# A two-layer graph network on one core: part of the node update moved beside layer 0, statistics in chunks, and a last stage in five chunks

**Profile.** The page is one execution under the profiler, slowest core; times in us unless marked ns, Lnnn a source line. Parts: engine busy times, 40 slices in busy tenths (PEclk is TensorE's granted clock), DMA queues, the critical chain, the costliest instruction groups (busy, mean ns, idle before and its releaser), DMA issues.

```text
span 8544.7 us, 114672 instructions
## 1 busy us (share of the span) xinstructions
PE 5246.7 (61%) x26549; PEld 4043.0 (47%) x26549; DVE 3572.5 (42%) x13889; ACT 1110.3 (13%) x1838; POOL 6182.4 (72%) x6510
## 2 busy tenths in 40 slices
PE   4888888888888888887844444444444444444444
PEld 3555656555555555555634333333333333333333
DVE  6344444333443443443444434333333333333336
ACT  2222222222222222222210000000000000000001
POOL 2777777777777777777657777777777777777773
PEclk9998989999889899998855555555555555555555
DMA  5332333333323333333332222222222222222222
GB/s 158 95 78 77 79 77 78 78 80 79 78 76 80 79 80 79 80 87 104 83 94 66 66 65 64 54 53 53 53 53 53 53 53 53 53 53 53 53 53 71
DMA packets 393173, 613.42 MB, mean 72 GB/s; under 512 B 171379, under 2 KB 248927, under 8 KB 392223
## 3 DMA queue, kind: packets, MB, share of 16 engines
q0 software_dynamic: 206336, 422.99, 19.2%
q1 hardware_dynamic: 186784, 189.85, 8.1%
HBM read 576.45 MB, written 35.92 MB: 72 GB/s over the span
## 4 chain that ended last, share of the span: by engine, by line
POOL 60%; issue 23%; PE 8%; DMA 5%; DVE 3%; POOLq 1%; SPq 1%; DVEq 0%; ACT 0%; ACTq 0%
POOL rows_ring L449 60%; PE bank L907 3%; DMA rows_ring<-p_table,idx 3%; PE bank L969 2%; DMA idx<-in_src_ring 1%; PE bank L966 1%; PE bank L904 1%; PE bank L1031 1%; POOLq L443 0%; DVE xq L629 0%; DVE acc L629 0%; POOLq L445 0%; DVE acc L614 0%; SPq L330 0%; DVE stat L597 0%
## 5 line engine op out<-in xcount | busy, mean ns | idle before, releaser
L449 POOL DMA_INDIRECT rows_ring<-p_table,idx x3224 | 3072.1, 953 | 1146.5 <-issue 1088.2
L780 DVE TENSOR_TENSOR acc<-acc,bank 128x128 f32 x6448 | 1833.5, 284 | 4837.8 <-PE bank L907 4827.0
L449 POOL DMA_INDIRECT rows_ring<-h_table,idx x3224 | 3057.3, 948 | 1026.4 <-issue 982.2
L907 PE MATMUL bank<-onehot,rows_ring 128*128 128x128 f32 x6448 | 1643.3, 435 | 2332.4 <-DMA rows_ring<-h_table,idx 2330.1
L907 PEld LDWEIGHTS bank<-onehot,rows_ring 128*128 128x128 f32 x6448 | 1412.3, 323 | 2563.2 <-issue 2363.4
L783 DVE TENSOR_SCALAR onehot<-iota,dloc,coef 128x128 f32<-128x128 f32 x6448 | 2336.7, 367 | 20.3 <-ACT coef L503 18.3
L907 PEld LDWEIGHTS bank<-wmat,work 128*128 128x128 f32 x7248 | 1097.6, 218 | 49.0 <-DVE acc L848 9.8
L907 PE MATMUL bank<-wmat,work 128*128 128x128 f32 x7248 | 1094.6, 302 | 12.0 <-DVE acc L848 10.4
L969 PE MATMUL bank<-work,we_sb 64*128 64x512 f32 x1612 | 985.1, 693 | 0.0
L907 PE MATMUL bank<-onehot,work 128*128 128x128 f32 x6448 | 941.6, 294 | 0.4 <-DVE onehot L783 0.2
L966 PE MATMUL bank<-ident,rows_ring 128*128 128x128 f32 x3224 | 546.7, 295 | 641.8 <-DMA rows_ring<-p_table,idx 636.4
(11 more groups left out here) (118 smaller groups left out, 837.3 us busy)
## 6 DMA issues: line engine op xcount, KB each, us to landing
work<-in_edge_t SPq DMA_DIRECT2D x403, 256.0 KB
rows_ring<-p_table,idx POOLq DMA_INDIRECT x3224
rows_ring<-h_table,idx POOLq DMA_INDIRECT x3224, 2.5
idx<-in_src_ring SPq DMA_DIRECT2D x404, 8.0 KB, 1.6
ht_rows<-rows_ring SPq DMA_DIRECT2D x25, 256.0 KB, 2.4
p_table<-rows_ring SPq DMA_DIRECT2D x25, 256.0 KB, 2.5
work<-ht_rows SPq DMA_DIRECT2D x25, 256.0 KB, 2.6
h_table<-work SPq DMA_DIRECT2D x25, 256.0 KB, 2.3
```

The lines of the kernel that those rows point to most:

```text
L449: pool.indirect_dma_start(out=rows_ring[:, 16 * h + G * k + j, :], out_offset=None, in_=table[:, :], in_offset=bass.IndirectOffsetOnAxis(a ...
L780: dve.tensor_tensor(win, win, ps_agg[k % 2][:, j * P:(j + 1) * P], ALU.add).then_inc(added, 1)
L907: ins = pe.matmul(tiles(dst)[t], left[t], right[t] if isinstance(right, list) else right, start=bias is None and n == 0, stop=n == len(pai ...
```

**Starting point.**

| what | value |
|---|---|
| time, median of 3 | 8546.06 us (8545.94 to 8547.5) |
| the profiled execution: time, span | 8546.5 us, 8544.7 us |
| busy share PE, DVE, ACT, POOL | 61%, 42%, 13%, 72% |
| chain of waits: POOL L449 (indirect DMAs) / issue | 60% / 23% of the span |
| L449 busy, gathers from h_table (layer 1), from p_table (layer 0) | 3057.3 us, 3072.1 us, x3224 each |
| last transfer of layer 0's chain lands, first gather of layer 1 starts | 4223.3 us, 4331.4 us |
| last transfer of layer 1 issued, span ends | 8370.0 us, 8544.7 us |

**Task.**

```python
h = relu(layernorm(x))                                    # 12500 nodes x 128
m = relu(concat(h[src], edge_attr) @ W_msg.T + b)         # 412500 edges
m = relu(m @ W_msg2.T + b2)
h_neigh = segment_sum(m, dst) / max(count, 1)
x = x + concat(h, h_neigh) @ W_apply.T + b_apply          # layer 0
h = relu(layernorm(x))
agg = unit(segment_sum(softmax_by_dst(edge_weight) * h[src], dst))
comb = unit(0.5 * (h @ W_self + b_self + agg @ W_nb + b_nb))
x = x + layernorm(comb) * gamma + beta                    # layer 1
```

**Change tried.** Layer 0 is run through `beside=layer0_and_pre` for 25 bodies from body PRE = 51 on. In each of them SyncE loads one batch of the transposed h (`ht_in`, a single buffer) and one batch of x (into `xq`) ahead of that body's index and edge loads, TensorE multiplies that batch with `wa1` after the body, and VectorE adds it to `xq`. Softmax steps now come every 4 bodies instead of every 8. Between the layers only the `wa2` product is left, taken from `acc` without ScalarE's copy. Row statistics and roots are computed for five chunks of batches (`CHUNKS1`), and ScalarE normalises (scale and bias per row) with Relu in the same instruction. The coefficients of layer 1 are staged in layer 0. After layer 1 the stage runs in five chunks (`CHUNKS2`): norms of one chunk beside the neighbour product of another, normalisation on ScalarE, gamma on GpSimd, and the final add on VectorE two chunks later.

The core of the diff (`edges0` is the rest of the old `loads0`, with its waits and loads unchanged; `pre_added` is the new semaphore):

```diff
+        def bodies(eng, body, between=(), beside=None):
 
 
 
             between = dict(between)
             body(0)
             at = 1
-            for stop in [*sorted(between), NBODY]:
+            for stop in [*sorted(between), PRE]:
                 if stop > at:
                     with eng.Fori(at, stop) as i:
                         body(i)
                 at = stop
                 if stop in between:
                     between[stop]()
+            beside = beside or body
+            beside(PRE)
+            with eng.Fori(PRE + 1, PRE + NBATCH - 1) as i:
+                beside(i)
+            beside(PRE + NBATCH - 1)
+            with eng.Fori(PRE + NBATCH, NBODY) as i:
+                body(i)
...
-        STRIDE = 8
+        CHUNKS1 = [range(0, 6), range(6, 12), range(12, 18), range(18, 23), range(23, NBATCH)]
+
+        CHUNKS2 = [range(0, 5), range(5, 11), range(11, 17), range(17, 22), range(22, NBATCH)]
+
+        def columns(arr, chunk):
+            return arr[:, chunk[0] * G:(chunk[-1] + 1) * G]
+
+        STRIDE = 4
         at_step = [1 + STRIDE * (n + 1) for n in range(11)]
 
+        PRE = at_step[-1] + 6
...
             def loads0(i):
+                c = i - PRE if isinstance(i, int) else None
+                if c is not None and 0 <= c < NBATCH:
+                    load_pre(c)
+                edges0(i)
+
+            def load_pre(c):
+                if later(c):
+                    sp.wait_ge(S["pre_added"], c)
+                sp.dma_start(ht_in, ht_rows[ds(c * P, P), :]).then_inc(S["ht_loaded"], 16)
+                if not isinstance(c, int) or c < NBATCH - 1:
+                    sp.dma_start(xq[:, ds(c * G, G), :], table_rows(x, c)).then_inc(S["x_reloaded"], 16)
+                else:
+                    sp.dma_start(xq[:, NTF - 1, :], x[(NTF - 1) * P:NTF * P, :]).then_inc(S["x_reloaded"], 16)
+                    sp.dma_start(xq[0:NREST, NTF, :], x[NTF * P:N, :]).then_inc(S["x_reloaded"], 16)
+
+            def edges0(i):
                 for h in range(2):
                     half = 2 * i + h
                     if later(i):
...
-            for stop, what in ((2, load_soft), (at_step[-1] + 1, lambda: store_scalars(1)), (at_step[-1] + 5, reload_x), (NBODY, lambda: loads0(NBODY))):
+            def reuse_x():
+                sp.wait_ge(S["pad_zeroed"], 2)
+                stage_scalars(1)
+                loads0(PRE)
+
+            for stop, what in ((2, load_soft), (at_step[-1] + 1, lambda: store_scalars(1)), (PRE, reuse_x)):
                 with sp.Fori(at, stop) as i:
                     loads0(i)
                 at = stop
                 what()
-
-
-            def load_ht(c, h, i):
-                if later(c, 4):
-                    sp.wait_ge(S["x1_in_psum"], c - 3)
-                else:
-                    sp.wait_ge(S["m1t_in_psum"], NG)
-                sp.dma_start(ht_in[h], ht_rows[ds(c * P, P), :]).then_inc(S2["ht_loaded"][h], 16)
-
-            rounds(sp, load_ht, 4)
-            sp.wait_ge(S["sums0_added"], T)
-            stage_scalars(1)
+            with sp.Fori(PRE + 1, PRE + NBATCH - 1) as i:
+                load_pre(i - PRE)
+                edges0(i)
+            loads0(PRE + NBATCH - 1)
+            with sp.Fori(PRE + NBATCH, NBODY) as i:
+                edges0(i)
+            edges0(NBODY)
+            sp.wait_ge(S["m1t_in_psum"], NG)
...
+            for c in range(NBATCH + 16):
+                if c < NBATCH:
+                    load_self(c)
+                if c >= 16:
+                    store_out(c - 16)
...
+            def scaled_rows(dst, src, c, func):
+                for t in range(G):
+                    at = c * G + t
+                    ins = act.activation(dst(t), src(t), func, bias=mean[:, at:at + 1], scale=sc_a[:, at:at + 1])
+                return ins
+
+            for n, chunk in enumerate(CHUNKS1):
+                act.wait_ge(S["var1_ready"], n + 1)
+                act.activation(columns(sc_a, chunk), columns(var, chunk), ACT.Sqrt, bias=eps[:, :], scale=1.0 / P).then_inc(S["root1_ready"], 1)
+                act.wait_ge(S["scale1_ready"], n + 1)
+                for c in chunk:
+                    h = c % 4
+                    if c >= 4:
+                        act.wait_ge(S2["h2_stored"][h], 16 * (c // 4))
+                    scaled_rows(lambda t: four(h2_out[h])[:, t, :], lambda t: xq[:, c * G + t, :], c, ACT.Relu).then_inc(S["h2_ready"], 1)
...
+            squared(CHUNKS2[0])
+            norm_roots(0, CHUNKS2[0])
+            for n, chunk in enumerate(CHUNKS2):
+                after = CHUNKS2[n + 1] if n + 1 < len(CHUNKS2) else ()
+                if after:
+                    squared(after)
+                    norm_roots(n + 1, after)
+                act.wait_ge(S["unit_arg_ready"], n + 1)
+                act.activation(columns(sc_b, chunk), columns(sc_b, chunk), ACT.Sqrt).then_inc(S["unit_root_ready"], 1)
+                act.wait_ge(S["var2_ready"], n + 1)
+                act.activation(columns(var, chunk), columns(var, chunk), ACT.Sqrt, bias=eps[:, :]).then_inc(S["root2_ready"], 1)
+                act.wait_ge(S["scale2_ready"], n + 1)
+                for c in chunk:
+                    def rows(t):
+                        return acc[:, (c * G + t) * P:(c * G + t + 1) * P]
+                    scaled_rows(rows, rows, c, ACT.Identity).then_inc(S["centred_ready"], 1)
...
+            def layer0_and_pre(i):
+                c = i - PRE
+                layer0(i)
+                dve.wait_ge(S["pre_in_psum"], c + 1)
+                dve.wait_ge(S["x_reloaded"], 16 * c + (32 if isinstance(c, int) and c == NBATCH - 1 else 16))
+                dve.tensor_tensor(q_rows(c), q_rows(c), four(ps_z[0][:, :]), ALU.add).then_inc(S["pre_added"], 1)
...
+            x1_sum(0)
+            for n, chunk in enumerate(CHUNKS1):
+                for c in chunk:
+                    if c + 1 < NBATCH:
+                        x1_sum(c + 1)
+                    dve.wait_ge(S["x1_added"], c + 1)
+                    for t in range(G):
+                        ins = dve.bn_stats(stat6[:, c * G + t, :], xq[:, c * G + t, :])
+                    if n and c == chunk[0]:
+                        x1_scale(n - 1, CHUNKS1[n - 1])
                 link(ins)
-                dve.sem_inc(S["x1_added"], 1)
-                row_stats(q_tile, c)
-
-            order.rounds(x1, 2)
-            link(dve.memset(keep[:, 2:3], 0.0))
-            mean_and_var()
-            dve.sem_inc(S["var1_ready"], 1)
...
+            invert_norms(0, CHUNKS2[0])
+            u_rows(0)
+            for n, chunk in enumerate(CHUNKS2):
+                for m, c in enumerate(chunk):
+                    if c + 1 < NBATCH:
+                        if c == chunk[-1]:
+                            invert_norms(n + 1, CHUNKS2[n + 1])
+                        u_rows(c + 1)
+                    ins = u_stats(c)
+                    if n and m == 0:
+                        unit_scale(n - 1, CHUNKS2[n - 1])
+                    if n and m == 1:
+                        last_scale(n - 1, CHUNKS2[n - 1])
+                    if n > 1 and finished < CHUNKS2[n - 1][0]:
+                        finish(finished)
+                        finished += 1
+                link(ins)
+                unit_arg(n, chunk)
+            while finished < CHUNKS2[n - 1][0]:
+                finish(finished)
+                finished += 1
+            unit_scale(n, chunk)
+            last_scale(n, chunk)
+            for c in range(finished, NBATCH):
+                finish(c)
...
+            def layer0_and_pre(i):
+                c = i - PRE
+                layer0(i)
+                pe.wait_ge(S["ht_loaded"], 16 * c + 16)
+                if later(c):
+                    pe.wait_ge(S["pre_added"], c)
+                products(ps_z[0][:, :], [(tiles(ht_in), w["wa1"])], "b_apply").then_inc(S["pre_in_psum"], 1)
...
+            pe.wait_ge(S["pre_added"], NBATCH)
+            for c in range(NBATCH):
+                if c == 4:
+                    fill(1)
+                if c >= 2:
                     pe.wait_ge(S["x1_added"], c - 1)
-                products(ps_z[h % 2][:, :], [(tiles(ht_in[h]), w["wa1"]), (tiles(sums_in[h % 2]), w["wa2"])], "b_apply").then_inc(S["x1_in_psum"], 1)
-
-            rounds(pe, x1, 4)
-            fill(1)
+                products(ps_z[c % 2][:, :], [(tiles(acc[:, c * G * P:(c + 1) * G * P]), w["wa2"])]).then_inc(S["x1_in_psum"], 1)
...
+            for c in CHUNKS2[0]:
+                norms(c)
+            for n, chunk in enumerate(CHUNKS2):
+                after = CHUNKS2[n + 1] if n + 1 < len(CHUNKS2) else ()
+                for m, c in enumerate(chunk):
+                    neighbours(c)
+                    for later_c in () if m < 2 else after[2 * (m - 2):2 * (m - 1)] if m + 1 < len(chunk) else after[2 * (m - 2):]:
+                        norms(later_c)
```

(185 more changed lines are left out.)

32 lines of the change are left out of this document (4 added, 28 removed).

**Effect.** Change in run time: +3.1%.

The changed kernel takes 8810.40 us (median of 8 runs, 8804.54 to 8814.68) against 8546.0 us before on the same chip (8 runs): the ratio is 1.031, with a 95% interval of 1.0298 to 1.0321. It is slower by 264 us. The profiled execution spans 8805.7 us, against 8544.7 us.

A forecast was written before the change was run, and what follows sets the result against it. The prediction took GpSimd's gathers, one every 1.25 us, to bound both layers. From 8546 us it added 370 for stops and took off 100 for savings between the layers and after layer 1: about 8816 us, range 8725 to 8935 us.

The forecast's parts named there:

- The stop: In 24 bodies of layer 0, GpSimd runs out of indices: 15 to 16 us each time, about +370 us.
- The way of the last rows to TensorE: Within each stop: a group's last gather starts at 1503.80 and TensorE takes it up at 1507.60, 3.8 us.
- TensorE's remaining products of the group: Within each stop: the last gather's products and the one-hot product behind them end at 1511.42, 3.8 us.
- The added product and VectorE's adds: Within each stop: about 1.5 us for the wa1 product with its bias, 1.7 us for VectorE's late adds.
- The two loads ahead: Within each stop: two loads issued ahead of the index load, 2 x 1.25 us, the spacing of SyncE's issues.
- The index load: Within each stop: 2.8 us for the load, about 1.5 us for the half megabyte queued before it.
- Between the layers: Between layers 0 and 1: 14 us of staging and most of 35 us of normalising go; with shorter x1, 50 us.
- The stage after layer 1: After layer 1: 43 us of norms hidden beside the neighbour product, ScalarE relieving VectorE; some 50 us saved.
- That the pauses would halve TensorE's clock: Slow rival, layer 0 bodies with added work: each lengthens by over 25 us, above 9050 us; no separate chance given.
- That the ring of 8 groups would hide the late index: Fast rival, layer 0: index load does not hold GpSimd up, 8446 us; faster by over 0.2% had chance 0.06.

**Why the prediction was right, and where it was not.**

**The cause.** The kernel is slower because SyncE's program holds back the index loads of GpSimd, which sets the pace of both layers. In 24 bodies of layer 0 SyncE first waits until the added work of the body before is finished, and only then loads the next body's indices; so GpSimd stops 24 times. The 24 waits took 316.6 us, of which 309 us are beyond its usual pause. With that wait and its two loads moved behind the index and edge loads, and all else kept, the kernel took 8487.49 us, where the kernel before took 8536.4 us on that chip: 49 us faster instead of 264 us slower. With only the first index load of each body moved ahead of the wait, and the edge loads still behind it, the kernel took 8495.96 us; so it is the index load that matters. The Trainium skill says in DMA: Bandwidth & Descriptors, Anatomy of one DMA, that DMA engines do not wait on semaphores, and that any wait happens on the issuing sequencer before dispatch. The traces agree: in the stop that begins at 2254 us SyncE issued its first load 0.19 us after VectorE's add had ended, and the index load third, 1.50 us after the first.

**The stop, said to be 15 to 16 us and 370 us in all: right in kind, too long.** It was 12.9 us on average and 309 us in all. The terms of the prediction in fact come to 17.6 us from the last gather to the next, which is 16.4 us a stop and 393 us in all; the 370 us stand for 15.4 us. Term by term, beside the stop that begins at 2254 us:

- The way of the last rows to TensorE was put at 3.8 us and took 2.5 us. The prediction took the gather at 1503.80 us for the last of its group. In the kernel before the last one starts a gather later; from its chain of waits:

```profile
1505.04 2.51 DMA rows_ring<-p_table,idx
1507.60 0.66 PE bank L966 x4
```

- TensorE's remaining products of the group came out as summed, 3.8 us. The added product and VectorE's adds were put at 3.2 us and took 2.6 us.
- The two loads ahead were put at 2.5 us and took 1.50 us. The price was SyncE's 1.25 us from one issue to the next at the turn between two bodies, where the end of SyncE's loop lies as well.
- The index load was put at 4.3 us with the half megabyte queued before it, and took 3.2 us. No row of the prediction gave a price for that half megabyte. With the quarter megabyte of x moved behind the edge loads, the mean over the 24 stops fell from 3.34 to 2.92 us; each stop became 1.1 us shorter, of which 0.7 us is the issue of that load.

**Between the layers, said to save 50 us: it saved 34.5 us.** The stretch between the last gather of layer 0 and the first of layer 1 fell from 111.7 to 77.2 us; it took 78.8 to 81.3 us in four more traces with the same code there. The staging and the separate normalising are gone, but VectorE's add and four row statistics set 1.4 us a batch, and ScalarE, with four narrow instructions a batch, ran behind it to the end: GpSimd began layer 1 at 4594.9 us, 24.9 us after the point (4570.0 us) from which the chain of waits runs mostly over ScalarE. That these instructions are what keeps it from 50 us is read from the chain, and no run tests it. The Trainium skill says in Perfetto Trace Analysis, DVE / Act Engine Instruction, that each ScalarE or VectorE operation on SBUF pays a fixed amount, which weighs most in small operands. The trace agrees in kind: the 100 instructions of 128 columns took 39.0 us, 0.39 each or 1.56 us for 512 columns, where one ScalarE instruction of another function over 512 columns took 0.62 us.

**The stage after layer 1, said to save 50 us: it saved 1 us.** This step failed. The argument was that 43 us of norms would be hidden beside the neighbour product, with ScalarE relieving VectorE. First, norms and products are both TensorE's work. In the kernel before, TensorE was busy for 29 of the 47 us of the products, which leaves 18 us free and not 43; in the kernel after the two kinds together keep TensorE busy for 83 us, where it was 72 us. VectorE was relieved, from 119 to 89 us, but that alone shortens nothing where it waits. Second, the argument did not follow the order within the engines. TensorE's products of a chunk stand between the norms of the next one; these need squares that ScalarE makes only when it has normalised the chunk before; and normalising a chunk needs the statistics of its products. So the engines take turns, 36.8 us a chunk, with TensorE idle for the 7.8 to 9.4 us of each normalisation. With the products of a chunk issued ahead of the norms, the stage took 154.0 us, against 168.3 to 173.7 us in four traces with the old order, which shows the order as part of the cause. TensorE's interrupted work was also granted a lower clock: 0.56 on average in this stage, and 397 ns a product, where the kernel before had 0.94 and 296 ns in its product stretch. How the rest divides between clock, narrow instructions and turns stays open.

**What was left out: one stop of the kernel before.** It waited 14.61 us for an index load, behind the reload of x on SyncE, and the change spreads that reload out. That saved 14.3 us.

**The sum.** The predicted terms, +370 and -100, gave 8816 us. The profiled executions differ by 261 us: +309 for the stops, -14 for the one that went, +3 in the rest of layer 0, -34.5 between the layers, -2.5 in layer 1 and behind it. Without the stops the change is worth about 49 us and not 100, which is also what the kernel with the index and edge loads first measured. The forecast came within 6 us of 8810.40 us because a stop priced 61 us too high in all stood against savings credited some 50 us too high: 49 us in the last stage and 15 us between the layers, less the 14 us that were left out. Its direction and cause were right; its closeness was luck.

**The rivals.** That the pauses would halve TensorE's clock did not happen: the stretch with the stops had a granted clock of 0.82 on average against 0.90 before, and its longest body took 55.4 us instead of 40, of which 14.3 us are wait for the index load. That the ring of 8 groups would hide the late index is refuted by the 24 waits; it holds rows that have been fetched, and fetching was what stopped. The Trainium skill says in Perfetto Trace Analysis, Optimization Strategy, that a gap which repeats on the busiest engine can mean too few buffers for the next tile; here the single buffer stayed and the gaps vanished when the order of the loads changed.

**What to carry to other kernels.**

A queue that feeds the bounding engine is part of the bounding path: before a load is added to it, ask what its wait waits for, and put it behind every load that is needed sooner. Moving work beside a bound loop can be nearly free on the engines, as here, and still cost more than it saves through the position of one wait. Work of one engine can't be hidden beside other work of the same engine beyond that engine's free time. In a stage split into chunks, follow each engine's program order around the ring before counting on overlap.

**What the runs showed of the hardware that was not expected.**

- With the edge loads held back behind the wait and the first index load ahead of it, TensorE waited 180 us for edge features in 24 bodies. The kernel took 8495.96 us, against 8487.49 us with the edge loads ahead as well; the 23 bodies 52 to 74 took 924.1 against 922.2 us, from the last gather before them to the first behind them. GpSimd, the bound, had to wait for room in its ring for only 9.8 us.
- 256 KB more in SyncE's queue ahead of an 8 KB index load delayed GpSimd's next gather by about 0.4 us beyond the issue (3.34 against 2.92 us from the load's issue, means of 24 stops). Behind the reload of all of x, in the kernel before, it was 4.67 us (3946.32 to 3950.99 us).
- In the last stage the same 200 products took 296 ns each in the kernel before, at a granted clock of 0.94 in their stretch; in turns with other work 363 to 397 ns, at 0.59 to 0.56 over the stage; and 344 ns at 0.60 when those of a chunk were issued together.
